# GpSimd issues all eight scatters of a half and the shared bias before the half's second root

**Trace summary.** How to read it: one execution, slowest core, us unless ns; L and a number is a source line. 1 busy time by engine, 2 the same in 40 slices (tenths; PEclk the granted TensorE clock), 3 DMA queues, 4 the chain that set the end, 5 groups by cost and what they waited for, 6 DMA issues and landing times.

```text
span 986.2 us, 28477 instructions
## 1 busy us (share of the span) xinstructions
PE 835.6 (85%) x10852; PEld 561.1 (57%) x10852; DVE 655.1 (66%) x1552; ACT 445.4 (45%) x755; POOL 328.4 (33%) x338
## 2 busy tenths in 40 slices
PE   2989989999999989998997787878786499999991
PEld 1645445555555555555555565656553389888881
DVE  6657677777777777777753467676757267666661
ACT  0322235555555555555564243535352155555551
POOL 5110001111111111111112232656567247667666
PEclk9999999999999999999999586878797699999996
DMA  5599541212213131312000330414246656676652
GB/s 165 170 189 202 146 131 36 72 46 61 56 42 76 31 75 38 76 33 65 4 4 18 110 105 23 130 56 156 72 162 162 175 111 108 103 119 112 105 87 22
DMA packets 96515, 90.07 MB, mean 91 GB/s; under 512 B 13283, under 2 KB 87984, under 8 KB 96256
## 3 DMA queue, kind: packets, MB, share of 16 engines
q1 hardware_dynamic: 79744, 70.89, 27.3%
q0 software_dynamic: 16640, 17.36, 10.2%
HBM read 46.93 MB, written 38.65 MB: 87 GB/s over the span
## 4 chain that ended last, share of the span: by engine, by line
PE 48%; DVE 21%; DMA 11%; issue 11%; POOL 5%; ACT 2%; POOLq 1%; SPq 1%; ACTq 0%; DVEq 0%
DVE mx L787 11%; PE banks L1414 10%; PE banks L1364 5%; PE banks L1340 5%; PE banks L1599 4%; POOL y L551 3%; PE banks L1329 3%; DMA y<-xn,blk_rows 2%; DMA y<-xn,w_raw 2%; PE banks L1365 2%; PE banks L1550 2%; PE banks L1360 2%; PE banks L1387 2%; PE banks L1442 2%; DMA y<-s_h,w_raw 2%
## 5 line engine op out<-in xcount | busy, mean ns | idle before, releaser
L787 DVE TENSOR_REDUCE mx<-banks 128x1 f32<-128x320 f32 (+2 forms) x576 | 279.5, 523 | 105.4 <-PE banks L1365 65.0
L1166 ACT ACTIVATE probs<-banks 128x640 f32<-128x640 f32 (+1 forms) x288 | 207.9, 775 | 177.9 <-PE banks L1395 157.4
L1414 PE MATMUL banks<-probs,v 128*32 128x128 f32 (+2 forms) x3840 | 128.9, 269 | 0.3
L1662 PE MATMUL banks<-xT,w_hi 128*128 128x256 f16 x640 | 112.5, 274 | 2.2 <-issue 2.0
L1414 PEld LDWEIGHTS banks<-probs,v 128*32 128x32 f32 x3840 | 90.0, 109 | 26.8 <-issue 4.5
L439 POOL TENSOR_TENSOR x_rows<-x_rows,att 128x256 f32<-128x256 f32 x32 | 23.1, 722 | 226.6 <-DVE att L830 226.6
L1364 PE MATMUL banks<-k_stack,q_stack 128*64 128x128 f16 x768 | 86.7, 237 | 11.8 <-DVE mx L787 1.9
L1365 PE MATMUL banks<-k_stack,q_stack 128*64 128x192 f16 (+1 forms) x768 | 86.7, 244 | 1.7 <-issue 1.7
L1662 PE MATMUL banks<-xT,w_lo 128*128 128x256 f16 x320 | 87.7, 274 | 0.0
L432 POOL DMA_DIRECT2D q_stack<-mT x64 | 32.0, 505 | 153.0 <-DVE mT L807 152.8
L1364 PEld LDWEIGHTS banks<-k_stack,q_stack 128*64 128x64 f16 x768 | 41.5, 107 | 70.1 <-DVE mx L787 39.3
(11 more groups left out here) (206 smaller groups left out, 1692.6 us busy)
## 6 DMA issues: line engine op xcount, KB each, us to landing
w_raw<-in_w_all SPq DMA_DIRECT2D x9, 768.0 KB, 6.2
blk_rows<-slots SPq DMA_DIRECT2D x20, 265.0 KB, 3.2
w_raw<-slots SPq DMA_DIRECT2D x20, 265.0 KB, 3.3
k_stack<-qk_parts SPq DMA_DIRECT2D x72, 64.0 KB, 2.2
q_stack<-qk_parts SPq DMA_DIRECT2D x72, 64.0 KB, 2.3
v_rows<-v_out SPq DMA_DIRECT2D x16, 272.0 KB, 4.6
v<-v_rows SPq DMA_DIRECT2D x8, 544.0 KB, 4.5
v<-v_rows SPq DMA_DIRECT2D x16, 272.0 KB, 5.9
```

The lines of the kernel that those rows point to most:

```text
L787: nc.vector.tensor_reduce(mx[:, pair, col:col + 1], WORK[r][:, 0:width], AX.X, ALU.max).then_inc(work_used[r], 1)
L1166: nc.scalar.activation(probs[q % 3][:, 2 * p:2 * p + 2, 0:width], ST[p][:, :, 0:width], ACT.Exp, scale=SCALE).then_inc(exped[p], 1)
L1414: last = nc.tensor.matmul(PO[32 * k:32 * k + 32, bank, at:at + tokens.stop - tokens.start], V[hf][:, which, key_tile, h * VW:h * VW + 32], ...
L1662: last = nc.tensor.matmul(ps[:, base + r, GROUP * m:GROUP * m + GROUP], w[:, e, which, c, P * m:P * m + P], (x_lo if lo else x_hi)[r][:, c ...
```

**Timings so far.**

| what | before |
|---|---|
| median of 3 runs | 986.52 us |
| lowest and highest | 981.28 and 991.13 us |
| profiled execution | 987.9 us, span 986.2 us |
| mean granted TensorE clock | 0.928 |
| busy: TensorE matmul | 835.6 us (85%) |
| busy: VectorE | 655.1 us (66%) |
| busy: ScalarE | 445.4 us (45%) |
| busy: GpSimd | 328.4 us (33%) |
| GpSimd scatters, line 515 | 64, 68.8 us busy, 1074 ns each |

**Reference program.**

```python
x = x + attn(layernorm(x), ...)
x = x + xattn(layernorm(x), ctx_1024, ctx_1024, ...)
# the last sublayer, with xt = layernorm(x)
scores = softmax(xt @ gate_w.T)
top_vals, top_idx = lax.top_k(scores, 2)
combine = sum(one_hot(top_idx, 8) * top_vals[..., None], axis=1)
for each expert e:
    h = silu(xt @ w1[e] + b1[e]) * (xt @ w3[e] + b3[e])
    y += combine[:, e, None] * (h @ w2[e] + b2[e])
z = silu(xt @ sw1 + sb1) * (xt @ sw3 + sb3) @ sw2 + sb2
x = x + (y + z)
```

**Change tried.** Within a step, GpSimd issued four scatters between the two roots, the other four behind the second root, and then the shared bias. It now issues the eight scatters and the bias between the two roots, and the second root last. Steps without scatters (0 to 2) keep what they have of this order: the bias of steps 1 and 2 now also comes before the second root.

```diff
                 if not last:
                     norm_scale(n + 1, 2 * n + 1, var2, mv2, var_eps, rs2, rstd2)
-                dispatch(early[:HALF // 2])
-                norm_scale(n, 2 * n + 2 if not last else 2 * n + 1, var3, mv3, var_eps3, rs3, rstd3)
-                dispatch(early[HALF // 2:])
+                dispatch(early)
                 if inner or last:
                     add_shared_bias(n - 1)
+                norm_scale(n, 2 * n + 2 if not last else 2 * n + 1, var3, mv3, var_eps3, rs3, rstd3)
 
             each_half(pool, step)
             add_shared_bias(2 * BATCH - 1)
```

**Predicted.** The prediction took a half-by-half relay between TensorE and VectorE, fed with roots by GpSimd, as the bound; -2.2 + 4.8 + 1.2 + 0.7 + 0.9 - 1.6 = +3.8 us on 986.5 gave 990.3 us, range 984 to 997.

**Outcome.** The edit cost 0.56% of the run time.

The changed kernel took 991.4 us as the median of 10 runs, the kernel before 986.02 us in as many runs beside them: a ratio of 1.0056, with a 95% interval of 1.0035 to 1.0077. By the measure of the prediction (1%) that is the same time; clear of noise it is about 5.4 us slower. The profiled execution took 991.0 us.

A forecast was written before the change was run, and what follows sets the result against it.

The forecast's parts named there:

- Step 2: Step without scatters: the shared bias runs some 11 us earlier, away from the routing operations, about 2.2 us off the path.
- Steps 4 and 6: Behind eight scatters the bias starts when the routing chain runs: 2 to 3 us on the path each time, +4.8 together.
- Step 3: Second root comes late, behind eight scatters and the bias; TensorE's transposes move from 635.83 to about 637: +1.2 us.
- step 6: Besides the bias on the routing, the second root comes late here too: +0.7 us.
- Step 7: Late second root +0.9 us; in the tail two biases go earlier and the subtraction into sh_lo loses its wait, -1.6.
- the last sixteen scatters: At the kernel's end, claimed to still wait for their slots; no term in the sum.
- The slower end of the forecast: VectorE's two-operand instructions stretch scatters, second roots come 2 us later, routing chains lose bias and root: about 998 us; slower 0.16.

**Why the prediction was right in its range and sign, and wrong in three terms of its sum.**

The steps below are the eight between the attention and the experts' blocks, one for each half of a sequence, counted from 0; the roots are GpSimd's reciprocal square roots, two in a step, on which VectorE's norms wait.

The main cause of the 5.4 us is the new place of the shared bias. It is an addition of 2.3 us on GpSimd, and VectorE's norms, its subtractions (sx_lo and sh_lo, the rests of operands split into two 16-bit parts) and its routing operations on two SBUF operands are held up when they meet it: in step 4 the bias ended at 653.30 us, and the routing operation that had met it at 653.39 us. Held back to moments at which VectorE has no such instruction on the path, and with the order of scatters and roots kept as the change has it, the kernel took 980.1 us: 0.72% less than before by the ratio beside its own runs of before, where the change took 0.56% more. That the bias only delays the second root is not the cause: with the bias right behind that root the kernel took 992.04 us.

The scatters' part of the change is a gain, hidden by the bias: with the bias held back alike, the time was 980.1 us (ratio 0.9928) with eight scatters ahead of the second root, 982.65 us (0.9981) with four and four. It lies in step 7, 37.12 us for 39.75 us, and comes for the most part through the bias again: with four and four the bias falls on the last sh_lo there (2.83 us for 1.23 us).

Point by point:

- Step 2, the bias leaves the routing operations, 2.2 us expected: right. That operation went from 2.39 us to 0.23 us. (The bias ran some 14 us earlier within the step, not the 11 us of the forecast.) The step won 3.2 us in all, and the other 1 us goes with TensorE's clock: in the stretch from the step's start to VectorE's first operation on the shared expert's products (s_h), in which TensorE was busy throughout, the same work took 7.16 us at a granted clock of 0.93, and 8.15 us at 0.81 before. The norm at the start of the step, which the bias of step 1 had held up before (2.18 us, now 1.37 us), is not shown to have won anything: with all biases held back it took 1.37 us too, and that stretch 8.33 us, at a clock of 0.80.
- Steps 4 and 6, the bias falls on the routing, 4.8 us expected for both: right in size, 4.4 us, though in step 6 on the instruction ahead of the routing. VectorE lost 1.8 us on a routing operation in step 4 (2.04 us for 0.23) and 2.55 us on the subtraction ahead of the routing in step 6 (3.77 us for 1.22).
- Step 3, the second root comes late, 1.2 us expected: 1.02 us. VectorE waited 2.05 us for it, and TensorE's transposes had 1.0 us of slack. The 0.7 us put down for the same in step 6 was wrong: no instruction there waited for the root.
- Step 1 was left out, and that is the first step of the forecast that failed. The forecast took the holding up to be a matter of operations with two SBUF operands in the routing chain. The norm, with one tensor operand in SBUF and two columns of scalars, is held up as well, and in step 1 the bias and the norm were both released by the first root: 3.40 us for 1.38 us, and 2.6 us of the step. With the bias of odd steps held back the step took 14.92 us again.
- Step 7 was mis-sized: 0.7 us of gain expected (1.6 us for the last sh_lo, less 0.9 us for the late root), 2.5 us measured. The subtraction into sh_lo won its 1.6 us. The 0.9 us put down for the late root does not show in the length. The norm did come late, and TensorE stood 1.41 us ahead of its transposes; but the bias had held up sx_lo ahead of that norm as well (2.64 us for 1.22 us), so that VectorE reached the norm only at 735.64 us, 0.2 us after the root was ready. What hid the delay is TensorE's clock at the start of the step: the stretch up to s_h, TensorE busy throughout, took 7.33 us at a granted clock of 0.91, and 8.56 us at 0.77 before. So the last sh_lo started 26.96 us into the step after and 26.83 us into it before. And the sentence that the last sixteen scatters "still wait for their slots" was wrong of the kernel before. There the slots (places in the experts' lists) were written at 749.39 us, and the first of these scatters started at 750.97 us, behind eight others; after, it followed the slots by 0.8 us, a gain of 0.8 us that the sum left out. GpSimd's timelines of these two scatters, before and after:

```profile
750.97 0.97 POOL L515 DMA_INDIRECT slots<-rows,slot  x1 [0.30 <-issue]
```

```profile
753.74 0.97 POOL L515 DMA_INDIRECT slots<-rows,slot  x1 [3.16 <-DVE slot L1045]
```

The slower end of the forecast, scatters stretched by VectorE's two-operand instructions, did not come: single scatters beside such instructions took up to 1.9 us for 0.97 us, but all 64 took 69.4 us for 68.8 us.

The sum came out at 3.8 us, against 4.0 us over steps 1 to 7 and 5.4 us in the medians, and that it came so near is luck. The 2.6 us of step 1 were left out, and so were 1.5 us by which steps 3 and 5 grew; against them stand the 1.8 us by which the gain of step 7 was too small, the 0.7 us of step 6 and the 1 us more of step 2, and about 2.2 us of these go with the granted clock in two stretches of one trace. No run here shows that the change brings that clock. What is not located is the 1.4 us between the steps and the medians: ahead of step 1, where the change alters nothing, the trace after was 1.2 us earlier than the one before, single executions of the kernel before lie between 981.28 and 991.13 us, and two single traces can't say more.

The Trainium skill, page "SBUF — State Buffer", section "Who interferes with whom", says that VectorE and GpSimd share one pair of SBUF ports, that one instruction holds it to its end, and that this concerns VectorE's operations with two SBUF inputs and copies or `tensor_scalar` in their two-port mode. By that rule the trace agrees: the operation on two SBUF inputs ended with the bias (653.39 and 653.30 us), the `tensor_scalar` of the norm took 3.40 us, and a reciprocal of 0.20 us ran through in the middle of a bias. In which mode the norm runs no run here shows; its 3.40 us fit the two-port mode.

**What to carry to other kernels.**

A long elementwise operation on GpSimd is not free because GpSimd is idle: look up which VectorE instructions run beside it, and put it where VectorE waits for another engine. Where two engines are released by the same result, they start together, and the operation off the path may hold up the one on it; a wait on a later event took some 11 us off this kernel (991.4 to 980.1 us), and only GpSimd paid for it: in even steps its addition took 3.94 us for 2.36 us. A reordering can hold a gain and a larger loss in one: undo its parts one by one before giving up the whole.

**What the runs showed of the hardware.**

- Which instruction holds the other up does not go by the recorded start alone. In step 6 after, sx_lo has its record from 702.15 us on, the bias from 702.48 us on, and sx_lo waited: 3.77 us, about the bias and its own 1.2 us. With the bias of odd steps held back the same came twice, 3.76 and 3.77 us, with the bias recorded 0.31 us behind sx_lo each time. A scatter of GpSimd ended within 0.1 us of the bias's start in each of these cases; whether that is the reason is not shown. Where w_lo, a VectorE operation of 1.75 us, started 0.03 us ahead of the bias (698.81 and 698.84 us, with the bias held back in all steps), it was the bias that waited, and took 3.94 us. The Trainium skill, page "SBUF — State Buffer", section "SBUF: two separate sides", gives the shared ports to whichever instruction starts first; by the recorded starts the w_lo case agrees and the sx_lo cases differ, and the measurement decides.
- The granted clock of TensorE moves a step by more than a microsecond. The kernel with eight scatters ahead of the second root and the bias right behind it has the same order of work as the kernel before in steps 0 to 2; its step 1 took 17.13 us at a mean granted clock of 0.60, that of the kernel before 15.40 us at 0.72, and TensorE was busy for 13.72 and 11.81 us in them. So differences of a single step below 2 us are read here only beside the durations of the instructions.
